# Score products of two attentions from rounded high and low parts, one feed each

## The chip, the cores and the metric

The kernel runs on one core of a Trainium2 chip. The metric is the device time of one execution in microseconds (us); lower is better. A profile of one execution gives the times of single instructions. PE is TensorE (the matrix engine), PEld its loads of stationary operands, DVE is VectorE, ACT is ScalarE, POOL is GpSimd, SPq is the queue in which SyncE issues DMAs.

## The reference

One program computes a whole stack on 2 sequences of 1024 tokens with 128 features in float32: sliding-window attention, a spectral feed-forward layer, a causal attention with rotated keys and queries ("global", the second attention), a banded attention, a location-weighted layer, two expert layers, a causal relu attention, and norms between them. The change is in the global and in the relu attention. Cut to what matters (16 heads of 8 features; the global one has 4 key heads, repeated):

```python
# global: q, k rotated and normed per head
scores = einsum('bhqd,bhkd->bhqk', q, k) / sqrt(HD)
probs = softmax(where(i >= j, scores, -1e30)); out = einsum('bhqk,bhkd->bhqd', probs, v)
# relu
scores = einsum('bhqd,bhkd->bhqk', q, k) / sqrt(D)
att = relu(scores) * causal; att = att / (sum(att) + 1e-9); out = einsum('bhqk,bhkd->bhqd', att, v)
```

## The kernel before

Activations stand transposed: 128 feature rows by 2048 tokens (chunks `c` of 512, `NC` = 4). Each engine has its own hand-written list of instructions; semaphores in the dictionary `q` tie the lists together. The SyncE list issues nearly all DMAs, in order.

**Layout of the heads.** The 128 rows of queries `qd` and keys `kn` (which is the tile `z`, in place) are four blocks of 32 rows, one for each `hd`. A block holds four heads (`g` = 0 to 3) of 8 rows each. To compute the scores of head `g` of each block, VectorE copies the keys with the rows of all other heads set to zero (`group_keys`, the tile `kz`); a score matmul then contracts 32 rows, of which 8 are not zero.

**The causal loop, `causal_attention(a)`**, runs for `a` = AG (global) and AR (relu). It has 8 passes (`PASSES`: sequence `b`, head group `g`) of 9 sets (`SETS`), 72 sets `n` in all. A set is one or two pieces (key tile `t` of 128 keys, a range of queries), 512 query columns wide in sum; the 9 sets of a pass have 12 pieces. For each set PE's list has `scores(n)` and then `values(n - 2)`.

- `scores(n)` is done for two pairs of heads; a pair is a unit `u` = 2n or 2n + 1. For each piece and head there are two matmuls, one for each half of 64 keys, in float32: 32 rows of `kz` by 64 keys stationary, up to 512 columns of `qd` moving. A float32 matmul stands in the trace as two records. A unit writes two PSUM banks; three such slots rotate, so unit `u` waits until unit `u` - 3 has been evicted.
- In AG, ACT evicts both units with an exponential (L957) and DVE masks the diagonal tiles (L1341). In AR, ACT evicts the even unit (L1019), DVE the odd one (L1398 with a mask, L1403 without), and POOL masks ACT's half (L738).
- `values(n)` multiplies the evicted cells with the values: 128 rows by 32 columns stationary, four heads side by side, in float32. It waits for both evictions and for the masks.

**Ahead of the loops.** `normed_heads(AG)` projects, rotates (DVE L1303, L1304, L1307), squares (ACT L912), takes the factor (ACT L919, L922) and multiplies (POOL L700), alternately for queries and keys of a chunk (`m` = 0 to 7). `relu_heads` projects queries and keys and takes their biases with ACT (L997, L1001) and DVE (L1378), and adds the bias of the values with DVE (L1383). Short bursts of bf16 matmuls into an unused bank (`stay_awake`, `bsb`) stand in some gaps. In SyncE's list the second load of the rotation table (1 MB) follows the last rotation product of AG, and then come the loads of the expert layer.

Of the kernel before, what the change touches and what calls it, by code (L numbers as in the profile page):

```python
# [23 lines left out]
F32 = mybir.dt.float32  # L24
BF16 = mybir.dt.bfloat16
BF16_NP = mybir.dt.np(BF16)
ALU = mybir.AluOpType
# [11 lines left out]
G = 4  # L39
# [63 lines left out]
def build(nc, xt, wp, vp, cp, bp, rope_q, rope_k, bias_q, bias_k, out):  # L103
    ctx = ExitStack()
    with ctx:
# [5 lines left out]


        x = sb("x", [P, T], F32)
        hz = sb("hz", [P, G * (S + SL) // 2], F32)
# [8 lines left out]
        rq = sb("rq", [P, G * (S + SL) // 2], F32)  # L123
# [9 lines left out]
        stf = sb("stf", [P, B * G * (S + SL) // 2], F32)  # L133
# [16 lines left out]
        kn = z  # L150
        probs = work[:].rearrange("p (n h s) -> p n h s", n=4, h=G)
# [38 lines left out]
        def by_head(cols):  # L190
            return cols.rearrange("p (h g d) -> p h g d", h=G, g=NG)

        def shared_key(cols):

            return cols.rearrange("p (d g) -> p g d", d=D).unsqueeze(1).broadcast_to([P, G, NG, D])
# [12 lines left out]
        def ch(t, c):  # L208
# [92 lines left out]
            kz=sem("group_keys_ready"),  # L301
            v=sem("heads_values_in_psum"),
# [20 lines left out]
        GLOBAL_COUNTS = dict(mm=8, t=8, rot=8, sq=8, var=8, ln=8, r=8, q=4, kn=4, kz=9, v=4, vf=4, sc=144, ex=144, mk=40,  # L323
# [3 lines left out]
        LOCAL_COUNTS = dict(GLOBAL_COUNTS, sc=32, ex=32, mk=16, pv=16, oe=4, oc=4, o=6)  # L327
        WAS = {a: {k: sum(n.get(k, 0) for n in (WINDOW_COUNTS, GLOBAL_COUNTS, LOCAL_COUNTS)[0:a]) for k in q}
               for a in (AW, AG, AL, AR)}
        s_wd = sem("weights_by_head")  # L330
        s_vz = sem("value_columns_set")
# [175 lines left out]

        def stack_loads(k):
            return 16 * (8 + 7 * (k // 4))
# [19 lines left out]
        def _(sp):  # L529
# [120 lines left out]

            sp.wait_ge(s_pad, 16)
# [18 lines left out]
        def _(pool):  # L670
# [21 lines left out]
            def normed_heads(a):  # L692
                was = WAS[a]
                for m in range(2 * NC):
                    c, rt_ = m // 2, rope_t[:, m % 4]
                    pool.wait_ge(q["r"], was["r"] + m + 1)
                    if m % 2:
# [3 lines left out]
                        .then_inc(q["kn" if m % 2 else "q"], 1)  # L701

# [38 lines left out]
            def dense_weights():  # L741

                pool.wait_ge(s_w, 32)
                for name in DENSE:
                    if name in ("l_wk", "l_wkr"):
                        src = shared_key(w_(name))
                    else:
                        src = w_(name).rearrange("p (g d h) -> p h g d", g=NG, d=D)
# [24 lines left out]
            for c in range(NC):  # L773
                pool.wait_ge(n_r, first_factor(2, c))
                pool.wait_ge(n_z, first(2, c))
                nc.gpsimd.tensor_tensor(ch(h, c), ch(h, c), nsq[:, c], ALU.mult).then_inc(s_h, 1)
            for b in range(B):
# [19 lines left out]
        def _(act):  # L797
# [196 lines left out]
            def relu_heads():  # L994
# [1410 lines left out]
```

## Time and profile before

| | before |
|---|---|
| three executions, us | 990.34, 991.05, 992.68 (median 991.05) |
| profiled execution, span from first to last instruction | 991.2 us |
| PE busy | 940.1 us (95%) |
| DVE, ACT, POOL busy | 533.5, 539.6, 151.8 us |
| granted PE clock, mean | 0.996 of full speed |

The profiled execution's own time is its span of 991.2 us, which lies among the three timed ones. Busy time is time in which at least one instruction of the engine runs, so instructions that overlap count once; the "mean ns" of a group is the length of one.

### The profile page before, as it was taken

How to read it: one execution, taken by the hardware profiler on the slowest of the kernel's cores; microseconds unless marked ns; L12 is line 12 of the kernel's file. 1: busy time of each engine (PE TensorE's matmuls, PEld its weight loads, DVE VectorE, ACT ScalarE, POOL GpSimd, SP SyncE). 2: the span in 40 equal slices, each digit the busy share in tenths (PEclk: the TensorE clock that was granted, in tenths of full speed). 3: DMA queues.
4: the chain of work that ended last, by engine and by line, in shares of the span. 5: the costliest groups of instructions: out<-in, count | busy, mean ns of one | idle time of the engine just before them, and what ended most of it. 6: DMA issues, size and time to landing. Idle time of an engine off the chain costs nothing.

```text
span 991.2 us, 23062 instructions
## 1 busy us (share of the span) xinstructions
PE 940.1 (95%) x10112; PEld 424.8 (43%) x10112; DVE 533.5 (54%) x870; ACT 539.6 (54%) x767; POOL 151.8 (15%) x164
## 2 busy tenths in 40 slices
PE   7789999999999989989999999989999999999998
PEld 4467743433333335754443444434333333443443
DVE  3567646533324266875665455556666666424554
ACT  6044546899999846646666612275555454545121
POOL 3101120501001004220010400001232232005000
PEclk9999999999999999999999999999999999999999
DMA  7744150100000000000000066100000000002651
GB/s 206 209 122 129 33 225 1 44 2 2 2 2 2 2 1 1 4 3 1 0 1 0 18 172 126 31 1 1 2 2 2 2 2 2 0 1 64 154 117 53
DMA packets 16764, 43.18 MB, mean 44 GB/s; under 512 B 4844, under 2 KB 5292, under 8 KB 15244
## 3 DMA queue, kind: packets, MB, share of 16 engines
q1 hardware_dynamic: 15692, 39.51, 15.0%
q10 hardware_dynamic: 972, 2.20, 0.7%
q8 instruction: 80, 1.31, 0.5%
q14 instruction: 20, 0.16, 0.1%
HBM read 36.91 MB, written 4.55 MB: 42 GB/s over the span
## 4 chain that ended last, share of the span: by engine, by line
PE 80%; ACT 9%; DVE 5%; DMA 2%; issue 2%; SPq 1%; ACTq 0%; POOL 0%; DVEq 0%; POOLq 0%
PE ps L1640 79%; ACT nrr L816 1%; ACT nrr L818 1%; DMA stf<-aux 1%; ACT nsq L809 1%; DVE mxq L1258 1%; ACT work L986 1%; ACT work L897 1%; ACT nrr L826 1%; DMA stf<-scr_k 1%; ACT nrr L823 0%; DMA x<-in_x 0%; PE ps L2088 0%; ACT nsq L842 0%; DVE aux L1414 0%
## 5 line engine op out<-in xcount | busy, mean ns | idle before, releaser
L1640 PE MATMUL ps<-rq,stf 32*64 32x512 f32 (+4 forms) x4096 | 197.7, 437 | 5.3 <-ACT work L986 2.3
L1640 PE MATMUL ps<-work,vbuf 64*32 64x128 f32 (+6 forms) x2992 | 186.2, 398 | 2.4 <-ACT work L897 1.2
L1640 PE MATMUL ps<-hz,wsb 128*128 128x512 f32 (+1 forms) x352 | 158.1, 598 | 7.0 <-ACT work L1058 4.4
L957 ACT ACTIVATE work<-ps 128x1024 f32<-128x1024 f32 x144 | 139.4, 1024 | 13.1 <-PE ps L1640 8.7
L1640 PEld LDWEIGHTS ps<-rq,stf 32*64 32x64 f32 x4096 | 88.8, 130 | 110.8 <-issue 79.9
L1019 ACT ACTIVATE work<-ps 128x1024 f32<-128x1024 f32 x72 | 73.6, 1024 | 75.7 <-PE ps L1640 75.7
L1640 PEld LDWEIGHTS ps<-work,vbuf 64*32 64x32 f32 (+1 forms) x2992 | 59.7, 107 | 111.6 <-issue 59.4
L1640 PEld LDWEIGHTS ps<-hz,wsb 128*128 128x128 f32 (+1 forms) x352 | 61.5, 185 | 83.1 <-issue 67.7
L1640 PE MATMUL ps<-bsb 128*64 128x512 bf16 (+1 forms) x378 | 82.2, 386 | 11.4 <-DVE mxq L1258 3.8
L1065 ACT ACTIVATE work<-ps 128x512 f32<-128x512 f32 x48 | 28.7, 597 | 117.2 <-PE ps L1640 117.2
L1341 DVE TENSOR_TENSOR work<-work,csb 128x1024 f32<-128x1024 f32 (+1 forms) x40 | 40.7, 1018 | 96.0 <-ACT work L957 95.6
L1640 PE MATMUL ps<-work,wsb 128*128 128x512 f32 (+1 forms) x176 | 86.9, 602 | 1.0 <-DVE work L1554 1.0
L1403 DVE TENSOR_SCALAR work<-ps 128x1024 f32<-128x1024 f32 (+3 forms) x72 | 68.5, 952 | 24.2 <-PE ps L1640 24.2
L897 ACT ACTIVATE work<-ps 128x512 f32<-128x512 f32 x64 | 37.4, 598 | 65.6 <-PE ps L1640 65.6
L1551 DVE TENSOR_TENSOR work<-ps,work 128x512 f32<-128x512 f32 x48 | 33.2, 692 | 63.8 <-ACT work L1065 40.6
L1640 PE MATMUL ps<-nsq,csb 128*128 128x512 f32 (+3 forms) x152 | 53.5, 531 | 4.8 <-ACT nsq L809 2.1
L1258 DVE TENSOR_REDUCE mxq<-ps 128x4 f32<-128x512 f32 x64 | 42.6, 688 | 24.1 <-PE ps L1640 22.9
L738 POOL TENSOR_TENSOR work<-work,csb 128x512 f32<-128x512 f32 (+1 forms) x40 | 36.4, 911 | 106.6 <-ACT work L1019 106.6
L1640 PEld LDWEIGHTS ps<-work,wsb 128*128 128x128 f32 (+1 forms) x176 | 31.8, 189 | 47.7 <-issue 33.6
L809 ACT ACTIVATE nsq<-ps 128x512 f32<-128x512 f32 x40 | 23.5, 588 | 52.7 <-PE ps L1640 52.7
L719 POOL TENSOR_SCALAR aux<-nsq,csb 128x1024 f32<-128x1024 f32 x8 | 27.9, 3492 | 140.5 <-DVE nsq L1328 109.1
L1398 DVE SCALAR_TENSOR_TENSOR work<-ps,csb 128x256 f32<-128x256 f32 x64 | 24.9, 421 | 30.4 <-PE ps L1640 30.4
(200 smaller groups left out, 1170.0 us busy)
## 6 DMA issues: line engine op xcount, KB each, us to landing
stf<-scr_w SPq DMA_DIRECT2D x32, 256.0 KB, 4.6
stf<-scr_w SPq DMA_DIRECT2D x64, 128.0 KB, 3.3
stf<-scr_q SPq DMA_DIRECT2D x12, 192.0 KB
wsb<-in_w SPq DMA_DIRECT2D x1, 2192.0 KB, 12.9
rq<-in_rq SPq DMA_DIRECT2D x2, 1024.0 KB, 10.4
stf<-scr_k SPq DMA_DIRECT2D x9, 204.0 KB
rq<-scr_k SPq DMA_DIRECT2D x6, 204.0 KB
hz<-scr_k SPq DMA_DIRECT2D x6, 204.0 KB
```

The source lines that it names most:

```text
L719: nc.gpsimd.tensor_scalar(nums[:, b * S:(b + 1) * S], half_out[0][:, b * S:(b + 1) * S], c_("part")[:, 0:1], None, ALU.mult).then_inc(q["s ...
L738: nc.gpsimd.tensor_tensor(cells, cells, c_("keep").unsqueeze(1).unsqueeze(1) .broadcast_to(list(cells.shape)), ALU.mult).then_inc(q["mk"], 1)
L809: nc.scalar.activation(nsq[:, c], bank(c), ACT.Square).then_inc(n_sq, 1)
L897: nc.scalar.activation(prob[:, st, hd], bank(n % 2), ACT.Exp, scale=SCALE).then_inc(q["ex"], 1)
L957: nc.scalar.activation(probs_of(n)[:, 2 * k:2 * k + 2].rearrange("p h s -> p (h s)"), two(slot(2 * n + k)), ACT.Exp, scale=SCALE).then_inc ...
L1019: nc.scalar.activation(probs_of(n)[:, 0:2].rearrange("p h s -> p (h s)"), two(slot(2 * n)), ACT.Relu, scale=SCALE).then_inc(q["ex"], 1)
L1065: nc.scalar.activation(moe[:, 0, f % 2], bank(f % 2), ACT.Silu).then_inc(m_sg, 1)
L1258: nc.vector.tensor_reduce(mxq[:, k % 2, 4 * u:4 * u + 4], bank(4 + m % 2).rearrange("p (t s) -> p t s", t=4), AX.X, ALU.max).then_inc(w_m, 1)
L1341: nc.vector.tensor_tensor(cells, cells, c_("keep").unsqueeze(1).unsqueeze(1) .broadcast_to(list(cells.shape)), ALU.mult).then_inc(q["mk"], 1)
L1403: ins = nc.vector.tensor_scalar(to[:, :, lo:hi], src[:, :, lo:hi], SCALE, 0.0, ALU.mult, ALU.max)
L1551: nc.vector.tensor_tensor(product, bank(2 + f % 2), moe[:, 0, f % 2], ALU.mult).then_inc(m_su, 1)
L1640: return nc.tensor.matmul(o, l, r, start=start, stop=stop, skip_group_check=True)
```

## The change

Float32 queries and keys are each split into a high part (the number rounded to the type float32r) and a low part (what is left). For one head there are then four products: high by high, low by high, high by low, low by low. The 8 rows of a head are stacked four times on the block's 32 rows, once for each product, so that one float32r matmul with all 128 keys stationary gives the sum of all four. The zeros of `kz` are no longer needed.

- **Layout**: the rows of a block are ordered feature first, head second (`by_head`, `shared_key`, `head`, `group`, the rotation tables), so that a head is every fourth row.
- **Parts in AG**: POOL makes the high and low part of the first two query chunks between its multiplications, DVE those of the first two key chunks; the other four chunks follow on POOL (`later_parts`). **In AR**: ACT writes `qd`, the query's high part (again from PSUM) and the key's high part; DVE adds the key's bias, takes the key's low part and adds the bias of the values; POOL takes the queries' low parts. The low parts replace `z` and `qd` in place.
- **Stacks**: for each pass SyncE issues 8 DMAs from on-chip memory to on-chip memory (`load_four`), 32 rows of 4 KB each, into one of two buffers `four`. Pass `k` of 2 or more is loaded once the scores of pass `k` - 2 are done.
- **Removed**: `group_keys` in AG and AR, and half of the score matmuls.
- **AR's entry**: PE projects two chunks and then their values; it waits for all key parts, runs six filling matmuls, waits for the values, runs six more (before: four in all).

```diff
+            def load_four(a, k):
+                was, (b, g) = WAS[a], PASSES[k]
+                cols, rows = slice(b * S, (b + 1) * S), slice(g, P, NG)
+                if k >= 2:
+                    sp.wait_ge(q["sc"], was["sc"] + 2 * NS * (k - 1))
+                for part, high, low, side in (("k", k_high, k_low, 1), ("q", q_high, q_low, 0)):
+                    for kind, src in (("h", high), ("l", low)):
+                        if g == 0:
+                            sp.wait_ge(q[part + kind], was[part + kind] + CB * (b + 1))
+                        for copy in range(2):
+                            i = 2 * copy + (kind == "l") if side else 2 * (kind == "l") + copy
+                            sp.dma_start(four[i:P:4, k % 2, side].bitcast(F32), src[rows, cols].bitcast(F32))\
+                                .then_inc(s_four[k % 2], 16)
...
+            load_four(AG, 0)
             sp.wait_ge(q["t"], WAS[AG]["t"] + 2 * NC)
             rope_load(1)
+            for k in range(1, len(PASSES)):
+                load_four(AG, k)
             shares(0)
+            for k in range(len(PASSES)):
+                load_four(AR, k)
...
+                    if a == AG and m in (1, 3):
+                        query_high(c)
+                    if a == AG and m in (2, 4):
+                        query_low(AG, m // 2 - 1)
...
             def relu_attention():
                 was = WAS[AR]
+                for c in range(NC):
+                    query_low(AR, c)
...
                     nc.scalar.activation(ch(qd, c), bank(c), ACT.Identity, bias=rb[:, 0:1]).then_inc(q["q"], 1)
-                for c in range(NC):
-                    act.wait_ge(q["v"], WAS[AR]["v"] + c + 1)
-                    act.wait_ge(q["kz"], WAS[AR]["kz"] + c + 1)
-                    nc.scalar.activation(ch(kn, c), bank(4 + c), ACT.Identity, bias=rb[:, 1:2])\
-                        .then_inc(q["kn"], 1)
+                    nc.scalar.activation(ch(q_high, c), bank(c), ACT.Identity, bias=rb[:, 0:1]).then_inc(q["qh"], 1)
+                    act.wait_ge(q["kn"], WAS[AR]["kn"] + c + 1)
+                    nc.scalar.activation(ch(k_high, c), ch(kr, c), ACT.Copy).then_inc(q["kh"], 1)
...
+                    if a == AG and m in (3, 5):
+                        key_high((m - 3) // 2)
+                    if a == AG and m in (4, 6):
+                        key_low(AG, (m - 4) // 2)
...
-                    if k + 1 < len(PASSES) and i == 4:
-                        group_keys(AG, *PASSES[k + 1])
...
                 if a == AR:
-                    pe.wait_ge(q["kz"], was["kz"] + 1)
-                    pe.wait_ge(q["kn"], was["kn"] + 1)
-                    stay_awake(4, 4)
+                    pe.wait_ge(q["kh"], was["kh"] + NC)
                     pe.wait_ge(q["kn"], was["kn"] + NC)
+                    stay_awake(4, 6)
                     pe.wait_ge(q["vf"], was["vf"] + NC)
+                    stay_awake(4, 6)
...
                     if i == 0:
-                        pe.wait_ge(q["kz"], was["kz"] + keys_of(a, n // NS))
+                        pe.wait_ge(s_four[k % 2], four_loads(a, k))
...
-                                for half in range(2):
-                                    at = b * S + t * P + HB * half
-                                    ins = mm(bank(slot(u) + hd % 2)[HB * half:HB * (half + 1), off:off + w],
-                                             kz[rows, g, at:at + HB], qd[rows, b * S + q0:b * S + q0 + w])
+                                ins = mm(bank(slot(u) + hd % 2)[:, off:off + w], four[rows, k % 2, 1, t * P:(t + 1) * P],
+                                         four[rows, k % 2, 0, q0:q0 + w])
```

In AR's `relu_heads` DVE's list becomes key 0, low 0, key 1, low 1, value 0, key 2, value 1, key 3, low 2, value 2, low 3, value 3, where `low(c)` waits for the key's high part and for the value matmuls of the chunk.

## Rows read from the trace of the kernel before

**Rows 1.** Groups of the page: instructions by line, count, busy us, mean ns, idle.

```profile
L1640 PE MATMUL ps<-rq,stf 32*64 32x512 f32 (+4 forms) x4096 | 197.7, 437 | 5.3 <-ACT work L986 2.3
```

**Rows 2.** The chain of waits, its two longest pieces: start, us, what.

```profile
194.84 149.52 PE ps L1640 x2215
...
683.33 151.75 PE ps L1640 x2248
```

**Rows 3.** Stretches: length, busy us of PE, PEld, DVE, ACT, POOL, granted clock.

```profile
194.00:346.40 152.40, 151.57 (x2274) 51.35 (x2276) 50.24 (x55) 139.17 (x144) 11.94 (x7) 1.00 0.01 2
346.40:366.00 19.60, 17.09 (x91) 6.50 (x84) 12.15 (x20) 9.54 (x17) 0.00 (x0) 0.91 0.00 1
...
394.00:435.00 41.00, 37.61 (x1339) 28.52 (x1339) 35.30 (x26) 26.90 (x38) 11.37 (x3) 1.00 0.02 4
...
681.00:835.90 154.90, 154.52 (x2321) 52.80 (x2322) 98.92 (x153) 78.13 (x81) 46.38 (x56) 1.00 0.01 2
```

**Rows 4.** Timeline of PE inside the global attention: start, us, instruction.

```profile
249.73 1.15 PE L1640 MATMUL ps<-rq,stf 32*64 32x512 f32 x16
250.82 1.06 PE L1640 MATMUL ps<-work,vbuf 128*32 128x512 f32 x8
251.81 1.24 PE L1640 MATMUL ps<-rq,stf 32*64 32x512 f32 x16
```

**Rows 5.** Timeline of PE: runs of bf16 matmuls, and 32-row matmuls 128 columns wide.

```profile
167.91 1.47 PE L1640 MATMUL ps<-bsb 128*128 128x512 bf16 x6 [1.89 <-DVE work L1304]
...
350.39 0.93 PE L1640 MATMUL ps<-aux,csb 32*128 32x384 f32 x8
351.25 0.82 PE L1640 MATMUL ps<-bsb 128*128 128x512 bf16 x3
```

**Rows 6.** Timeline of ACT inside the global attention.

```profile
252.97 1.94 ACT L957 ACTIVATE work<-ps 128x1024 f32<-128x1024 f32 x2
255.13 3.10 ACT L957 ACTIVATE work<-ps 128x1024 f32<-128x1024 f32 x3 [0.23 <-PE ps L1640]
```

**Rows 7.** Groups by form between 200 and 340 us.

```profile
L957 ACT ACTIVATE work<-ps 128x1024 f32<-128x1024 f32 x132 | 128.0, 1021 | 12.5 <-PE ps L1640 8.2
```

**Rows 8.** The relu attention's evictions: groups of the page.

```profile
L1019 ACT ACTIVATE work<-ps 128x1024 f32<-128x1024 f32 x72 | 73.6, 1024 | 75.7 <-PE ps L1640 75.7
...
L1403 DVE TENSOR_SCALAR work<-ps 128x1024 f32<-128x1024 f32 (+3 forms) x72 | 68.5, 952 | 24.2 <-PE ps L1640 24.2
...
L1398 DVE SCALAR_TENSOR_TENSOR work<-ps,csb 128x256 f32<-128x256 f32 x64 | 24.9, 421 | 30.4 <-PE ps L1640 30.4
```

**Rows 9.** Timeline of DVE at the start of the relu attention.

```profile
684.48 2.36 DVE L1403 TENSOR_SCALAR work<-ps 128x1024 f32<-128x1024 f32 x2 [0.85 <-PE ps L1640]
```

**Rows 10.** Timeline of all engines at the global attention's entry.

```profile
186.16 1.47 POOL L700 TENSOR_TENSOR rq<-work 128x512 f32<-128x512 f32 x1 [2.53 <-ACT work L922]
...
189.09 0.38 SPq L588 DMA_DIRECT2D rq<-in_rq  x1
...
192.07 1.95 PE L1640 MATMUL ps<-rq,stf 32*64 32x512 f32 x24
...
193.74 3.80 ACT L957 ACTIVATE work<-ps 128x1024 f32<-128x1024 f32 x4
```

**Rows 11.** Timeline of all engines at the relu attention's entry.

```profile
677.60 1.95 PE L1640 MATMUL ps<-wsb,hz 128*128 128x128 f32 x16
...
678.53 2.47 DVE L1383 TENSOR_TENSOR vbuf<-ps,wsb 128x512 f32<-128x512 f32 x4
...
681.11 1.95 PE L1640 MATMUL ps<-rq,stf 32*64 32x512 f32 x24 [0.69 <-issue]
```

**Rows 12.** DMA issues by tile: count, size, median us from issue to landing.

```profile
stf<-scr_w SPq DMA_DIRECT2D x32, 256.0 KB, 4.6
stf<-scr_w SPq DMA_DIRECT2D x64, 128.0 KB, 3.3
```

**Rows 13.** Timeline of SyncE's DMA queue, the first expert layer.

```profile
567.41 20.55 SPq L562 DMA_DIRECT2D stf<-scr_w  x16
```

More of the change, by code:

```diff
@@ L24 @@
 F32 = mybir.dt.float32
+F32R = mybir.dt.float32r
 BF16 = mybir.dt.bfloat16
@@ L110, in sem, with again @@
             return ctx.enter_context(nc.semaphore(name))
+        def again(first_of, parts):
+            with ExitStack() as room:
+                tile = room.enter_context(nc.sbuf_tensor(first_of[0], *first_of[1:]))
+            return [tile] + [sb(*part) for part in parts]
         x = sb("x", [P, T], F32)
-        hz = sb("hz", [P, G * (S + SL) // 2], F32)
+        half_room = G * (S + SL) // 2
+        hz, _, k_low, _ = again(("hz", [P, half_room], F32), [("hz_ahead", [P, T], F32), ("k_low", [P, T], F32R),
+                                                             ("hz_behind", [P, half_room - 2 * T], F32)])
         h, z = hz[:, 0:T], hz[:, T:2 * T]
@@ L150, in build @@
         kn = z
+        kr = work[:, 4 * S:4 * S + T]
         probs = work[:].rearrange("p (n h s) -> p n h s", n=4, h=G)
@@ L330, in build @@
         s_wd = sem("weights_by_head")
+        s_four = [sem(f"four_terms_loaded{i}") for i in range(2)]
         s_vz = sem("value_columns_set")
@@ L1375, in relu_heads, with key, low, value @@
                 was = WAS[AR]
-                for c in range(NC):
+                bv = w_("r_bv")
+                def key(c):
                     dve.wait_ge(q["mm"], was["mm"] + 2 * c + 2)
-                    nc.vector.tensor_scalar(kz[:, 0, c * CH:(c + 1) * CH], bank(4 + c), rb[:, 1:2], group_mask(0),
-                                            ALU.add, ALU.mult).then_inc(q["kz"], 1)
-                bv = w_("r_bv")
-                for c in range(NC):
+                    nc.vector.tensor_scalar(ch(kr, c), bank(4 + c), rb[:, 1:2], None, ALU.add).then_inc(q["kn"], 1)
+                def low(c):
+                    dve.wait_ge(q["kn"], was["kn"] + c + 1)
+                    dve.wait_ge(q["kh"], was["kh"] + c + 1)
+                    dve.wait_ge(q["v"], was["v"] + c + 1)
+                    nc.vector.tensor_tensor(ch(k_low, c), ch(kr, c), ch(k_high, c).bitcast(F32), ALU.subtract)\
+                        .then_inc(q["kl"], 1)
+                def value(c):
                     dve.wait_ge(q["v"], was["v"] + c + 1)
@@ L1384, in relu_heads @@
                                             bv.unsqueeze(1).broadcast_to([P, 4, P]), ALU.add).then_inc(q["vf"], 1)
+                key(0)
+                low(0)
+                key(1)
+                low(1)
+                value(0)
+                key(2)
+                value(1)
+                key(3)
+                low(2)
+                value(2)
+                low(3)
+                value(3)
             def relu_attention():
@@ L1843, in relu_heads @@
                 was, n = WAS[AR], N_OF[AR]
-                for c in range(NC + 1):
-                    if c < NC:
+                for c0 in range(0, NC, 2):
+                    for c in (c0, c0 + 1):
                         pe.wait_ge(n_z, 4 * n + c + 1)
```

86 lines of the change are left out of this document (59 added, 27 removed).

## The prediction

> **What bounds the kernel now.** I read four things in this order: the groups of the page, the chain of waits, stretches of the span, and then the timeline inside the loops. The page puts the score matmuls first: 4096 records, 197.7 us of busy time [rows 1]. Their number checks the reading of the loop: 8 passes of 12 pieces, 4 heads, 2 halves and 2 records are 1536 for each causal attention, and the banded attention has the other 1024. The chain of waits shows where time is decided: two pieces of about 150 us on PE, one in each causal attention [rows 2]. The stretches give their lengths, 152.4 us (AG) and 154.9 us (AR), with PE busy throughout at full clock [rows 3]. In AG, ACT is busy for 139.2 of 152.4 us; in AR, no other engine is above 98.9.
>
> Inside AG the order of work on PE repeats: 16 score records start at 249.73, the 8 value records at 250.82, the next scores at 251.81 [rows 4]. So scores take 1.09 us and values 0.99 us of each set. Two numbers explain the size. At 2.4 GHz, the upper of the two clock levels, 512 columns take 0.213 us in one feed. Six bf16 matmuls take 1.47 us and three take 0.82 us, 0.217 us for one more [rows 5]: that is one feed. A float32 set of scores is four feeds, 0.853 us, plus 0.24 us in which the loads and the change from one shape to the other show; values are 0.853 plus 0.14. Hence the eight 32-row tiles of a set already run beside each other.
>
> ACT is the reader's trap. An exponential is 1.02 us long, but two of them take 1.94 and three 3.10 [rows 6]: back to back they start 0.92 us apart, and every second one starts late, released by PE: over 140 us ACT stands idle for 12.5 us [rows 7]. Two starts are 1.84 us, against 2.08 us that PE takes for a set. PE sets the pace of AG too, but ACT stands only 12% behind.
>
> **The change, step by step.**
>
> *Scores.* Each piece and head goes from four records to one, from four feeds to what one float32r matmul costs. No float32r matmul stands in the trace. From below its cost is one feed, 0.213 us, as bf16; from above four, 0.853 us, as float32; one float32 record is two feeds. I take one feed: the operand is reduced in width, as the split into two parts shows it must be, and the bf16 row is the nearest of reduced width. The tiles become 32 rows by 128 columns. The trace has such tiles: eight records of four 32-row tiles, 384 columns in float32, start at 350.39, and the next matmuls at 351.25 [rows 5]. Four of them one after another would be 2.56 us; 0.64 us plus 0.22 us is what side by side gives. So a set of scores costs 0.21 + 0.25 = 0.46 us, and PE has 0.46 + 0.99 = 1.45 us of work in a set.
>
> *AG.* PE's 1.45 us falls below ACT's 1.84 us: ACT becomes the bound. 144 starts at 0.92 us are 132.5 us; I add 2 us for the filling of the slots, 134.5 us against 152.4 us: 18 us less. From above, if scores still took two feeds PE would have 1.66 us, still under ACT; from below nothing passes ACT. DVE has at most 50.2 us here [rows 3] and loses seven `group_keys` that were hidden, worth nothing. The remainder on POOL (`later_parts`, 8 instructions of at most 1.5 us each, as the slowest of its products [rows 10]) is 12 us of a stretch in which POOL has 12 us of work, and it is due only at pass 4, 67 us in.
>
> The Trainium skill says the same from the other side: its page "TensorEngine Tiling (Array Packing)", section "PSUM Bottleneck", holds that faster tiles leave the emptying of PSUM as the bottleneck. By that rule AG ends at ACT's pace, as the sum has it; by PE's work alone AG would fall to 104 us, and the kernel would gain 30 us more.
>
> *AR.* Here each set is evicted by two engines. ACT has one of 1.02 us per set plus the copies, 0.92 us apart. DVE has 68.5 + 24.9 us for 72 sets [rows 8], 1.30 us per set by length; its instructions overlap at their ends as ACT's do (two of a full set take 2.36 us together [rows 9]), so I count 1.2 us per set back to back. PE has 1.45 us and is the bound, but the lists interlock: with three slots, the second unit of a set waits until ACT has evicted the first unit of the set before. After a burst of scores that is about 0.2 us until ACT starts, 1.02 us of eviction and some 0.1 us back, then 0.3 us of scores: 1.6 us, of which values hide 0.99. Where this wait shows, a set takes 1.6 us; where it does not, 1.45. I take 1.53 us: 110 us against 154.9, 45 us less. From below, DVE alone gives 93 us by the length of its instructions (61 us less); from above, 1.6 us throughout gives 115 (40 less). Six `group_keys` leave DVE, whose list is covered by PE's, so again nothing.
>
> *Loads.* A pass needs 8 DMAs of 128 KB. Such a size lands 3.3 us after issue [rows 12]. They overlap: sixteen of 256 KB went out in 20.55 us [rows 13], 1.28 us each although one needs 4.6 to land, which is 204 GB/s. At that rate 1 MB takes 5.1 us and is whole after 8.4. A buffer is free for one full pass, 16.8 us in AG and 13.8 in AR, so the loads are hidden with 5 us to spare in the tighter one. They are on-chip on both sides, which the trace shows only for one of 32 KB; the rate is therefore the open point (second rival).
>
> *AG's entry.* The last part of pass 0 is the low part of query chunk 1. POOL takes it after its product of `m` = 4, which runs 186.16 to 187.63 [rows 10]: 1.3 us more, 188.9. Then two DMAs go out behind the six others, 0.64 us apart at the rate above, and the last lands 3.3 us after its issue, at 193 to 194. Scores start now at 192.07, but the first exponential only at 193.74, behind ACT's own list. Scores of one unit are 0.4 us, so the first exponential falls between 193.7 and 194.8: 0 to 1 us late, and DVE's additional instructions beside POOL's may add another. I take +1. Behind `load_four(AG, 0)` in SyncE's list stands the rotation table, issued at 189.09 now, then about 2 us later; it is needed only by the banded attention, after this one.
>
> *AR's entry.* PE now projects chunks 2 and 3 and only then multiplies their values: the last value matmuls end at about 681.3 instead of 679.5 [rows 11]. DVE still has low 3 and value 3 behind them, about 0.65 us each (four biases take 2.47 [rows 11]), with the key's high part on ACT ahead: 683. Six filling matmuls of 0.217 us follow: 684.3, against 681.11 now. The stacks for pass 0 are issued from about 676 on and whole by 684. I take +3; at worst +5.
>
> *Sum.* 991.2 - 18 - 45 + 1 + 3 = 932.2 us. The profiled span of 991.2 and the median of 991.05 are the same number for this purpose. Predicted: 932 us.
>
> **The rivals.**
>
> *Two feeds for a float32r matmul.* For it speaks that a float32 record is two feeds long. PE then has 1.66 us for a set; AG stays with ACT, AR goes to about 1.75 us a set, 126 us: 29 us less instead of 45. 948 us. Chance 0.07.
>
> *The loads become the bound (ends slower).* If on-chip DMAs of 32 rows did not overlap, each would cost its 3.3 us, 26.4 us for a pass against 19.2 now. Two attentions of 8 passes are 422 us instead of 307: about 1110 us. It decides from 18.9 us for a pass, 2.4 us for one DMA; below 1.7 us for one it costs nothing. Against it stands the row of sixteen issues; for it, that no transfer of this form is in the trace. Chance 0.07.
>
> The Trainium skill's page "DMA: Bandwidth & Descriptors", section "Anatomy of one DMA", gives each DMA a constant part of about 2 us (for the path through GpSimd), mostly the receipt of the last write. If that part were paid once for every DMA in turn, a pass would need some 18 us by an estimate from that page, and most of the gain would be gone. The landing time of 3.3 us agrees with such a constant; the rate of issue shows that it isn't paid in turn.
>
> *The 32-row tiles run one after another.* If two of these 128-column tiles cannot be fed together, four single feeds are 0.85 us, as now: nothing gained, the entries lost. 995 us, slower. Against it, the eight records at 350.39. Chance 0.05.
>
> *The clock falls in AG.* PE will be busy 1.45 of 1.84 us. Had it only half the clock there, its 1.07 us of feeding would double to 2.5 us a set: AG 181 us, 29 more than now, 979 us in sum. The banded attention, PE busy 37.6 of 41 us in short pieces, kept 1.00; 0.91 was granted only between 346 and 366 us, with PE idle 2.5 of 19.6 us [rows 3]. Chance 0.03.
>
> *The forecast* has the remaining 0.78; its own range, from the bounds above, is 912 (AR at DVE's pace, AG 134, no loss at the entries) to 945 (AR 115, AG 140, entries +6).
>
> **How the numbers follow.** 932 us is the likeliest case. The range of 914 to 950 us holds nine tenths of it and the case of two feeds: about 0.78 together. Within 0.2%, about 2 us, is what a measurement of this kernel can't tell from no change. Faster by more: 0.78 + 0.07 + 0.03 = 0.88. Slower by more: 0.07 + 0.05 = 0.12, of which I give 0.01 to no change, where a slow rate of loads happens to cancel the gain.
>
> **What would show it.** Score records: 384 for each causal attention, in bursts whose next values start 0.45 us later. In AG, ACT busy without gaps, exponentials 0.92 us apart, the stretch 134 us; PE idle about a fifth of it at clock 1.00. In AR, a set every 1.5 us, with PE and DVE both nearly full. SyncE's queue waits for scores, never PE for a load except in pass 0. The prediction is wrong if PE waits at the first set of each pass (loads), if a burst of scores takes over 0.6 us (feeds, tiles), if the granted clock in AG leaves 1.00, or if the masks and POOL's parts delay the values so that ACT in AG still has gaps.

## The result and the profile after

| | before | changed |
|---|---|---|
| median of 4 executions, us | 990.69 (988.28 to 992.68) | 934.20 (933.26 to 936.19) |
| profiled execution: own time, span | span 991.2 | 933.26, span 931.5 |
| PE, DVE, ACT, POOL busy, us | 940.1, 533.5, 539.6, 151.8 | 877.6, 531.7, 534.2, 173.5 |
| granted PE clock, mean | 0.996 | 0.990 |

The ratio is 0.943, with a 95% interval of 0.940 to 0.946: 56.5 us faster. 932 us was predicted.

To see where the time went, I cut both traces at the same events: the start of DVE's first rotation product for the global attention (AG), of the first and last exponential, of the first `qd` of the relu attention (AR), and of the first and last of ACT's evictions. Lengths in us:

| | start of the span to first rotation product | to first exponential | exponentials | to first `qd` | to first eviction | evictions | rest |
|---|---|---|---|---|---|---|---|
| before | 166.6 | 27.2 | 151.6 | 325.1 | 11.8 | 149.6 | 159.3 |
| changed | 164.4 | 29.5 | 132.1 | 323.3 | 14.5 | 107.7 | 159.9 |

The loops give 19.5 and 41.9 us, the entries take back 2.3 and 2.7 us; that is 56.4 us, as the difference of the medians. The two profiled spans differ by 59.8 us; the other 3.3 stand in the first, fourth and last columns. The first and fourth hold no part of the two loops or entries and differ between executions: over the profiles of twelve executions, of the changed kernel and of the experiments below, they run from 164.0 to 169.9 and from 322.7 to 325.9. Every execution with its span on record took 1.8 to 2.2 us more than its span. So the profiled execution before, given as its span of 991.2 us, took some 993 us by that, and was not one of the three whose median is 991.05.

The groups of the page that answer to [rows 1, 7, 8] (columns as there):

```profile
L1031 ACT ACTIVATE work<-ps 128x1024 f32<-128x1024 f32 x144 | 132.3, 1501 | 1.4 <-PE ps L1745 1.4
L1745 PE MATMUL ps<-four 32*128 32x512 f32 (+3 forms) x768 | 108.0, 417 | 2.9 <-ACT work L1031 1.1
...
L1093 ACT ACTIVATE work<-ps 128x1024 f32<-128x1024 f32 x72 | 73.6, 1024 | 36.5 <-PE ps L1745 36.4
...
L1510 DVE TENSOR_SCALAR work<-ps 128x1024 f32<-128x1024 f32 (+3 forms) x72 | 68.5, 952 | 5.9 <-PE ps L1745 4.5
```

The score matmuls of both causal attentions are 768 records, 384 each: one record for a piece and head. ACT stands idle for 1.4 us between the exponentials, where it stood idle for 12.5 [rows 7].

The stretches that answer to [rows 3]: length, busy us of PE, PEld, DVE, ACT, POOL, granted clock, share of DMA, GB/s.

```profile
193.90:327.70 133.80, 131.75 (x1134) 49.07 (x1138) 46.18 (x48) 132.36 (x146) 21.35 (x15) 0.96 0.16 63
663.30:775.70 112.40, 111.40 (x1170) 41.46 (x1170) 94.74 (x146) 77.81 (x81) 45.71 (x54) 1.00 0.16 62
```

In AG both PE and ACT now look full. Which of them bounds it is told by the chain of waits between 193 and 330 us: first its shares, then some of its pieces, where before there was one piece of PE [rows 2].

```profile
by line: ACT work L1031 66.5%; issue 25.8%; PE ps L1745 6.8%; DVE work L1429 0.5%; ACT work L993 0.5%; ACT vbuf L1003 0.3%; ACT work L996 0.0%
...
213.68 0.05 issue
213.73 1.78 ACT work L1031 x2
...
250.84 1.34 ACT work L1031
252.19 0.49 issue
```

PE has 6.8% of it, 6.0 us of that in one piece near the start. "Issue" is time in which the engine waited for nothing that the profile shows; nearly all such pieces stand between two exponentials. In AR the chain is still PE's, in two long pieces:

```profile
665.83 84.23 PE ps L1745 x817
750.08 24.73 PE ps L1745 x249
```

PE's timeline in AG, which answers to [rows 4], and ACT's, which answers to [rows 6]:

```profile
251.21 0.91 PE L1745 MATMUL ps<-four 32*128 32x512 f32 x4
252.05 1.06 PE L1745 MATMUL ps<-work,vbuf 128*32 128x512 f32 x8
253.04 0.91 PE L1745 MATMUL ps<-four 32*128 32x256 f32 x8
```

```profile
249.93 7.14 ACT L1031 ACTIVATE work<-ps 128x1024 f32<-128x1024 f32 x7
```

A set takes 1.83 us on PE (251.21 to 253.04). Values still take 0.99 us of it. A burst of four score records has 0.84 us, more than in AR below, because its second pair waits for a slot that ACT has yet to empty: between 200 and 320 us PE's weight loads for the scores wait 41.3 us for ACT's exponentials. Seven exponentials stand without a gap. PE's timeline in AR:

```profile
700.76 0.61 PE L1745 MATMUL ps<-four 32*128 32x512 f32 x4
701.30 1.07 PE L1745 MATMUL ps<-work,vbuf 128*32 128x256 f32 x16
702.30 0.57 PE L1745 MATMUL ps<-four 32*128 32x384 f32 x8
702.80 1.06 PE L1745 MATMUL ps<-work,vbuf 128*32 128x512 f32 x8
...
726.78 0.51 PE L1745 MATMUL ps<-four 32*128 32x512 f32 x4
727.21 1.07 PE L1745 MATMUL ps<-work,vbuf 128*32 128x512 f32 x8
728.21 0.68 PE L1745 MATMUL ps<-four 32*128 32x512 f32 x4
728.82 1.07 PE L1745 MATMUL ps<-work,vbuf 128*32 128x256 f32 x16
```

From one start to the next, scores take 0.54 and 0.50 us and values 1.00: a set every 1.5 us. Later in the loop short and long bursts of scores take turns, here 0.43 and 0.61 us. The 48 bursts that start between 690 and 765 us take 0.43 to 0.67 us, 0.53 in the mean. In those of four records the second pair starts 0.01 us behind the first where the burst is shortest, and 0.19 us behind it where it is longest.

### The profile page after: what moved, and what is told of

The parts are those of the page before. It is cut to its first block, busy times and chain, and to the rows that moved or that the text cites. A ratio compares the mean times of both kernels' runs of the same rounds, so it can differ in the third digit from the quotient of the medians.

```text
span 931.5 us, 18622 instructions
## 1 busy us (share of the span) xinstructions
PE 877.6 (94%) x7816; PEld 411.2 (44%) x7816; DVE 531.7 (57%) x863; ACT 534.2 (57%) x771; POOL 173.5 (19%) x180
## 4 chain that ended last, share of the span: by engine, by line
PE 63%; ACT 20%; DVE 7%; issue 5%; DMA 2%; SPq 1%; POOL 1%; ACTq 0%; DVEq 0%; POOLq 0%
PE ps L1745 62%; ACT work L1031 10%; ACT nrr L890 2%; ACT nrr L892 2%; ACT nsq L883 1%; DMA stf<-aux 1%; DVE mxq L1332 1%; ACT work L971 1%; ACT work L1060 1%; DVE work L1385 1%; DVE work L1381 1%; ACT nrr L900 1%; ACT nrr L897 1%; DVE work L1382 1%; POOL work L719 0%
## 5 line engine op out<-in xcount | busy, mean ns | idle before, releaser
L1031 ACT ACTIVATE work<-ps 128x1024 f32<-128x1024 f32 x144 | 132.3, 1501 | 1.4 <-PE ps L1745 1.4
L1745 PE MATMUL ps<-four 32*128 32x512 f32 (+3 forms) x768 | 108.0, 417 | 2.9 <-ACT work L1031 1.1
L1745 PEld LDWEIGHTS ps<-four 32*128 32x128 f32 x768 | 54.5, 185 | 109.9 <-issue 52.0
L1093 ACT ACTIVATE work<-ps 128x1024 f32<-128x1024 f32 x72 | 73.6, 1024 | 36.5 <-PE ps L1745 36.4
L790 POOL TENSOR_SCALAR aux<-nsq,csb 128x1024 f32<-128x1024 f32 x8 | 29.5, 3684 | 115.9 <-DVE nsq L1416 85.6
L1745 PEld LDWEIGHTS ps<-bsb 128*64 128x64 bf16 (+1 forms) x386 | 26.1, 105 | 36.1 <-issue 8.3
```

Source lines behind the costliest of these rows:

```text
L790: nc.gpsimd.tensor_scalar(nums[:, b * S:(b + 1) * S], half_out[0][:, b * S:(b + 1) * S], c_("part")[:, 0:1], None, ALU.mult).then_inc(q["s ...
L1031: nc.scalar.activation(probs_of(n)[:, 2 * k:2 * k + 2].rearrange("p h s -> p (h s)"), two(slot(2 * n + k)), ACT.Exp, scale=SCALE).then_inc ...
L1093: nc.scalar.activation(probs_of(n)[:, 0:2].rearrange("p h s -> p (h s)"), two(slot(2 * n)), ACT.Relu, scale=SCALE).then_inc(q["ex"], 1)
L1745: return nc.tensor.matmul(o, l, r, start=start, stop=stop, skip_group_check=True)
```

## The experiments

Each was timed beside the kernel before on the same chip. Ratios are to it; the changed kernel has 0.943. The kernel before took 992.5 to 993.5 us on these chips, against 990.69 on the first one, so totals stand some 2 to 3 us above those of the first measurement; that is a part of why several lie above their expected ranges. "AG loop" is the column of exponentials above, "AR loop" that of evictions, from the profile of each. A difference in the total under about 3 us is not told apart by these intervals, but inside a profile the entries and the AR loop repeat to some 0.1 us and the AG loop to 1.1 us, where the granted clock is much the same.

| experiment | median, us | ratio, 95% | first product to first exponential | AG loop | `qd` to first eviction | AR loop |
|---|---|---|---|---|---|---|
| changed | 934.2 | 0.943 (0.940 to 0.946) | 29.5 | 132.1 | 14.5 | 107.7 |
| four feeds, AG | 958.9 | 0.965 (0.963 to 0.967) | 29.6 | 153.7 | 14.5 | 109.0 |
| four feeds, AR | 980.5 | 0.986 (0.985 to 0.988) | 29.5 | 131.4 | 15.1 | 151.8 |
| scores twice | 954.6 | 0.962 (0.959 to 0.966) | 29.5 | 134.1 | 14.8 | 124.7 |
| half values, AR | 923.9 | 0.931 (0.929 to 0.932) | 29.5 | 132.0 | 14.5 | 96.7 |
| loads twice | 938.4 | 0.945 (0.943 to 0.948) | 29.5 | 132.1 | 14.5 | 107.7 |
| filled entry, AG | 937.3 | 0.944 (0.941 to 0.947) | 29.5 | 130.8 | 14.5 | 109.2 |
| low part of one input | 934.6 | 0.941 (0.938 to 0.944) | 29.0 | 132.1 | 14.5 | 107.7 |
| low parts of keys last | 937.0 | 0.944 (0.941 to 0.947) | 28.8 | 132.5 | 14.5 | 107.6 |
| fewer fills, AR | 937.2 | 0.944 (0.941 to 0.947) | 29.5 | 131.4 | 13.1 | 107.7 |
| the three entry edits | 935.7 | 0.941 (0.939 to 0.944) | 28.8 | 130.5 | 13.1 | 110.6 |
| changed, again | 937.7 | 0.944 (0.941 to 0.947) | 29.5 | 132.0 | 14.5 | 109.2 |

**Four feeds in AG.** The stacks and the shape of the tiles stay; the same words are read as float32.

```diff
-                                ins = mm(bank(slot(u) + hd % 2)[:, off:off + w], four[rows, k % 2, 1, t * P:(t + 1) * P],
-                                         four[rows, k % 2, 0, q0:q0 + w])
+                                ks, qs = four[rows, k % 2, 1, t * P:(t + 1) * P], four[rows, k % 2, 0, q0:q0 + w]
+                                if a == AG:
+                                    ks, qs = ks.bitcast(F32), qs.bitcast(F32)
+                                ins = mm(bank(slot(u) + hd % 2)[:, off:off + w], ks, qs)
```

> The changed kernel, but in the global attention alone the score matmuls read the same stacked parts as float32 instead of float32r: the same number of matmuls and the same tiles, loads, parts and waits, four feeds instead of one. Feed theory: PE has 0.853 + 0.24 + 0.99 = 2.08 us in a set again, the attention goes from 133.8 back to about 152 us, total about 952 to 954 us. Rival, shape theory (the gain comes from half as many matmuls, 128 columns instead of 64, and from the masked keys that are gone): most of the gain stays, total below 940 us.

958.9 us; the AG loop takes 153.7 us, 2.2 more than before the change. The group of exponentials on the page:

```profile
L1031 ACT ACTIVATE work<-ps 128x1024 f32<-128x1024 f32 x144 | 139.4, 1022 | 15.4 <-PE ps L1745 12.5
```

ACT has its gaps again, 15.4 us. So neither the tiles of 128 columns nor half the number of matmuls nor the missing `group_keys` are worth anything here: the whole gain of AG is the number of feeds.

**Four feeds in AR.** The same edit with `a == AR`.

> The same in the relu attention alone: float32 there, float32r in the global attention. Feed theory: a set is 2.1 us again, the loop goes from 112.3 back to about 154 us, total about 976 us (973 to 978). Shape theory: most of the gain stays, below 950 us. The six key masks that left VectorE are gone here as well, so if these had bound the relu attention the time would stay near 934.

980.5 us, 2 us above the range; the AR loop takes 151.8 us, again 2.2 more than before. Three feeds less are 44.1 us over the 71 steps from the first eviction to the last: 0.62 us a set, 0.207 us a feed.

**Scores twice.** Every score matmul is issued twice into the same place.

```diff
-                        for t, q0, w, off in SETS[i]:
+                        for t, q0, w, off in 2 * SETS[i]:
```

> Every score matmul of both attentions is issued twice in a row, same operands and same result. It prices a float32r matmul beside others. One feed (0.213 us for 512 columns): PE has 1.45 + 0.21 = 1.66 us in a set; the global attention stays at ScalarE's 1.84 us (0 to 2 us longer), the relu attention grows by 72 x 0.21 = 15 us: total 949 us (945 to 953). Two feeds: PE has 1.45 + 0.43 = 1.88 us in a set, the global attention grows by 3 us or more and the relu attention by 31: total about 970 us. Tiles fed one after another: 72 x 0.85 in each attention, over 1030 us.

954.6 us. The AR loop grows by 17.0 us, 0.24 us a set: a float32r score matmul of 512 columns is one feed (0.213 us at 2.4 GHz) and a little for the load. The AG loop grows by only 2.0 us. PE's timeline in AR:

```profile
700.42 0.75 PE L1745 MATMUL ps<-four 32*128 32x512 f32 x8
701.10 1.07 PE L1745 MATMUL ps<-work,vbuf 128*32 128x384 f32 x16
702.10 0.90 PE L1745 MATMUL ps<-four 32*128 32x512 f32 x8
702.93 1.07 PE L1745 MATMUL ps<-work,vbuf 128*32 128x512 f32 x8
```

Both parts follow: in AG, PE has room for a second set of scores, although it showed 131.75 busy of 133.80 us; in AR it has none. The Trainium skill's page "Perfetto Trace Analysis", section "Identifying the Most-Contended Engine", says that the busy share of matmuls is a poor measure of how near TensorE is to its limit. The trace agrees: 98% busy, and further work that costs 17.0 us in AR costs 2.0.

**Half values in AR.** The widths of the value matmuls are halved, except where they start a sum.

```diff
-                            ins = mm(bank(6 + q0 // CH)[32 * hd:32 * hd + 32, q0 % CH:q0 % CH + w], lhs,
-                                     probs_of(n)[:, hd, off:off + w], g % 2 == 0 and t == 0, False)
+                            v = w // 2 if a == AR and not (g % 2 == 0 and t == 0) else w
+                            ins = mm(bank(6 + q0 // CH)[32 * hd:32 * hd + 32, q0 % CH:q0 % CH + v], lhs,
+                                     probs_of(n)[:, hd, off:off + v], g % 2 == 0 and t == 0, False)
```

> In the relu attention the value matmuls run over the first half of their columns only (all but those of the first key tile of the even head groups, which open the sums), so part of the values is left out. It takes about 0.4 us of PE work from a set and nothing from any other engine. If PE's work bounds the relu attention, it falls from 1.56 us a set until VectorE stops it at 1.2 to 1.3 us: 112.3 to about 93 us, total 915 us (911 to 920). If VectorE bounds it already, under 3 us are gained (931 or more). If the interlock of the three PSUM slots with ScalarE's evictions sets the pace (score burst, eviction, next second unit), the value matmuls lie beside it and 4 to 8 us are gained (926 to 930).

923.9 us, outside all three ranges: the AR loop falls by 11.0 us to 96.7, 1.36 us a set. The halved values fell from 1.00 to 0.57 us; with the sets that keep their width the mean is 0.66, some 24 us less in all. PE's and ACT's timeline show where the rest went:

```profile
699.70 1.10 PE L1745 MATMUL ps<-four 32*128 32x512 f32 x4
700.73 0.64 PE L1745 MATMUL ps<-work,vbuf 128*32 128x256 f32 x8
701.30 0.52 PE L1745 MATMUL ps<-four 32*128 32x512 f32 x4
701.75 0.64 PE L1745 MATMUL ps<-work,vbuf 128*32 128x192 f32 x16
702.32 1.09 PE L1745 MATMUL ps<-four 32*128 32x512 f32 x4
```

```profile
699.23 2.04 ACT L1093 ACTIVATE work<-ps 128x1024 f32<-128x1024 f32 x2 [0.58 <-PE ps L1745]
701.84 2.04 ACT L1093 ACTIVATE work<-ps 128x1024 f32<-128x1024 f32 x2 [0.57 <-PE ps L1745]
```

Every second burst of scores now takes 1.03 us instead of 0.45, as it waits for a slot; ACT evicts in pairs, two sets in 2.61 us; DVE is busy 89.5 of the 97 us from 663 to 760. So PE set AR's pace at 1.52 us, and the slots with their two evicting engines stop it at 1.31 here. Whether it is the slots or DVE alone, at 92% busy, this run does not tell apart. The loop's first microseconds ran at a lower clock (0.50 from 4 to 6 us behind the first eviction), which probably lengthened the 96.7 us by some 1.4, the cost of such a fall in the last experiments.

**Loads twice.** For each of the loads of pass 2 and later, a second DMA of the same size goes out, from on-chip memory to DRAM.

```diff
+                            if k >= 2:
+                                sp.dma_start(spill[4 * side + i, k + len(PASSES) * (a == AR)],
+                                             csb[i:P:4, 0:S]).then_inc(s_spill, 16)
...
```

> From pass 2 on every load of a stack is followed by a second DMA of the same size and rows, from constants on the chip to unused memory, for which nothing waits: 2 MB instead of 1 MB a pass in the same queue. Theory (loads are hidden; 8 issues take 5 us and a pass 14 to 16.6 us): 16 issues take 10 us, the last stack part lands by about 12 us, nothing is lost in the global attention and at most 3 us in the relu attention, total within 3 us of the changed kernel. Rival (the loads are near their bound, or take bandwidth from the engines): PE waits at the first set of each pass, 2 us or more in each of 12 passes, over 20 us lost.

938.4 us, and both loops unchanged to 0.1 us (132.1 and 107.7). The DMA issues of the page (count, size, median us to landing):

```profile
spill<-csb SPq DMA_DIRECT2D x96, 128.0 KB, 2.1
...
four<-k_high SPq DMA_DIRECT2D x32, 128.0 KB, 2.0
```

The stacks are hidden even with 2 MB of DMAs a pass. The added 1 MB goes to DRAM and not to on-chip memory, so stacks of twice the size were not tried.

**Filled entry of AG.** More bf16 matmuls in the gap ahead of the last sums of squares, and three behind each of the first two sets.

```diff
-                        stay_awake(pair(a, m - 2) + 1, 5)
+                        stay_awake(pair(a, m - 2) + 1, 11 if a == AG else 5)
...
+                    if a == AG and n < 2:
+                        stay_awake(6, 3)
```

> At the global attention's entry PE gets more filling matmuls: 11 instead of 5 ahead of the last variance product, and 3 after the scores of each of the first two sets. It changes nothing else. In the changed kernel PE had half the clock from 193 to 203 us, and ScalarE lost about 1.4 us in it. Theory (PE's gaps at the entry cost the clock, and the clock costs ScalarE's supply): the granted clock stays at 1.00 over the entry, the first eight exponentials are 0.92 us apart, 1 to 2 us are gained. Rival (ScalarE is bound anyway and makes it up): within 0.5 us of the changed kernel.

The total does not tell (937.3 us, intervals overlap; AR's loop took 1.5 us more in that execution), but the AG loop does. Ten microseconds from the first exponential on, of the changed kernel, and then of this one:

```profile
193.92:203.92 10.00, 8.65 (x42) 2.26 (x42) 2.32 (x2) 8.61 (x12) 10.00 (x10) 0.53 0.49 193
```

```profile
195.65:205.65 10.00, 9.32 (x74) 3.53 (x73) 2.13 (x2) 10.00 (x14) 10.00 (x10) 1.00 0.51 194
```

In the changed kernel the granted clock there is 0.53 of 2.4 GHz, mostly the lower level of 1.2 GHz: the two-microsecond stretches from 194 to 202 us all show 0.50. With the filling it is 1.00, ACT is idle for 0.2 us instead of 1.4, and the AG loop takes 130.8 us; it takes 131.4 to 132.5 in the eight profiles with the fall and the same work, 132.0 in the mean and 132.1 in the changed kernel's first. The fall stands in the profile of every kernel here whose AG entry has few feeds and no such filling (0.50 to 0.66, nine of them); it is absent where the scores of AG have four feeds, and in the two with the filling.

**Low part of one input.** DVE's low part of the keys in AG is replaced by a product with zero, which reads one operand instead of two.

```diff
-                nc.vector.tensor_tensor(ch(k_low, c), ch(kn, c), ch(k_high, c).bitcast(F32), ALU.subtract)\
-                    .then_inc(q["kl"], 1)
+                nc.vector.tensor_scalar(ch(k_low, c), ch(kn, c), 0.0, None, ALU.mult).then_inc(q["kl"], 1)
```

> At the global attention's entry VectorE writes zeros from one input (the key times 0) in place of the low part of the first two key chunks (key less high part, two inputs), so that part is left out. Number of instructions and waits are the same. In the changed kernel these two take 1.76 us each beside GpSimd, and the sum behind them 1.68. Theory (two-input VectorE instructions and GpSimd block each other, and this, not the DMAs, makes the entry late): 0.5 us each, GpSimd's products back to 1.3 us, the first exponential 1.5 to 2.5 us earlier after the first filling matmuls, total 1 to 2.5 us less. Rival (the entry waits for the DMAs of pass 0): no more than 0.5 us.

934.6 us; the entry is 0.5 us shorter (29.0 us), where 1.5 to 2.5 were expected. The instruction beside POOL's:

```profile
187.77 1.82 POOL L742 TENSOR_TENSOR rq<-work 128x512 f32<-128x512 f32 x1 [1.51 <-ACT work L996]
188.38 1.49 DVE L1396 TENSOR_SCALAR k_low<-hz 128x512 fp32r<-128x512 f32 x1
```

It takes 1.49 us where two inputs took 1.76, and the kernel before has a one-input instruction of that shape in 0.47 us where POOL is idle: it is held up too. So the edit took little of the collision away, and says little about what the rest of it costs.

**Low parts of the keys last.** DVE makes both low parts after its last sum; the loads of the queries' parts go ahead of them.

```diff
...
-                    if a == AG and m in (4, 6):
-                        key_low(AG, (m - 4) // 2)
+                    if a == AG and m == 7:
+                        key_low(AG, 0)
+                        key_low(AG, 1)
```

> At the global attention's entry VectorE takes the low parts of the first two key chunks after its last rotation sum (m = 7) instead of after m = 4 and m = 6, and the loads of a stack go in the order high keys, high queries, low queries, low keys. Theory (VectorE's list, stretched where it and GpSimd hold each other up, makes the entry late by 2.3 us): the last sum is over 2 us earlier, counted from the first filling matmul; the low keys are then the last part to land, so the first exponential comes 1 to 2 us earlier than in the changed kernel (28.15 us after the first filling matmul). Rival (the entry is bound by ScalarE's or PE's chain, or by the loads): under 0.5 us.

DVE's last sum (L1385 in the changed kernel) ends 2.8 us earlier, measured from the first rotation product, but the first exponential starts only 0.7 us earlier (28.8 us), where 1 to 2 were expected:

```profile
193.84 0.73 PE L1747 MATMUL ps<-four 32*128 32x512 f32 x6 [2.62 <-DMA four<-k_low]
...
194.38 1.94 ACT L1032 ACTIVATE work<-ps 128x1024 f32<-128x1024 f32 x2 [1.42 <-PE ps L1747]
```

Now PE waits 2.62 us for the last part of the stacks, whose DMAs go out at 191.19, when DVE has made the low parts; ACT, whose own list is done, stands idle for 1.42 us. DVE's list and the loads are both near the limit: taking one away uncovers the other.

**Fewer fills at AR's entry.** Nine filling matmuls ahead of the wait for the values and none behind, for six and six.

```diff
-                    stay_awake(4, 6)
+                    stay_awake(4, 9)
                     pe.wait_ge(q["vf"], was["vf"] + NC)
-                    stay_awake(4, 6)
```

> At the relu attention's entry the filling matmuls are 9 ahead of the wait for the values and none behind it, instead of 6 and 6. The stack of pass 0 is whole before. Theory (the second six stand on the path): first scores 1.4 us earlier, 1.2 us gained. Rival (the first scores wait for the stack of pass 0 instead, or PE's clock falls): under 0.5 us or a loss.

The entry takes 13.1 us instead of 14.5, about the price of six bf16 matmuls at 0.217 us (1.3 us). The total shows nothing of it (937.2 us).

**The three entry edits together, and the changed kernel again.**

> The edits of three runs together: low keys last with the new order of loads, the additional filling matmuls at the global attention's entry, 9 and 0 instead of 6 and 6 filling matmuls at the relu attention's. Theory: the gains lie at different places and add up, 1 to 2 + 1.3 + 1.2 us: 3.5 to 4.5 us under the changed kernel on this chip. Rival: what is gained at an entry is lost in the loop behind it: under 1.5 us.

> The changed kernel itself, beside the two others on the same chip, as their base. Expected 934 to 938 us, between the 934.2 us of its first measurement and what a chip with a slower kernel before would give.

935.7 and 937.7 us: 2.0 us apart, with overlapping intervals, where 3.5 to 4.5 were expected; so a gain of the three edits is likely and not shown. Their entries and AG loop keep what the single edits gave, but the AR loop takes 110.6 us. The twelve microseconds from 4 before the first eviction of AR to 8 behind it, of the first profile of the changed kernel, of the three edits and of the changed kernel again:

```profile
659.84:671.84 12.00, 10.34 (x87) 3.75 (x85) 9.15 (x14) 6.00 (x6) 3.32 (x5) 1.00 0.25 98
```

```profile
659.55:671.55 12.00, 10.94 (x64) 4.12 (x66) 8.23 (x12) 4.84 (x6) 4.29 (x5) 0.75 0.32 123
```

```profile
662.37:674.37 12.00, 10.35 (x63) 3.14 (x63) 7.99 (x11) 5.00 (x5) 3.32 (x5) 0.86 0.25 98
```

Of the twelve profiles, seven have a clock of 1.00 throughout these microseconds. The other five (four feeds in AG, half values, filled entry, three edits, changed again) have it at 0.50 from 4 to 6 us behind the first eviction, the three edits from 4 to 8. Among the profiles with the same work in AR, the loop takes 107.6 to 107.7 us without the fall (five), 109.0 to 109.2 with it (three) and 110.6 with the longer one: the fall costs 1.4 to 2.9 us. The one kernel had both, clock 1.00 with a loop of 107.7 us and 0.86 with 109.2, and fewer fills alone kept 1.00. What tips it was not found.

## Why the prediction was right, and where it missed

**Bound and feeds: right.** The three feeds were the whole gain of the loops, 0.62 us a set in AR where PE stayed the bound. The rival of two feeds is excluded by the scores issued twice (0.24 us a set), that of tiles one after another by bursts of 0.43 to 0.67 us, which are under the 0.85 us of four single feeds.

**AG: right in size and cause.** 18 us were predicted and 18.6 measured between the same stretches (152.4 to 133.8 us), 19.5 from first to last exponential. The exponentials start 0.924 us apart in the mean (132.1 us over 143 steps) against 0.92 in the sum. PE's own work is far below, as the doubled scores show. The sign by which I meant to see it was wrong: not a fifth of PE's time is idle but 2.05 us of 133.8, since a burst that waits for a slot in its middle is shown busy. The chain and ACT's idle time are the views that tell.

**AR: the set right, the term mis-sized.** 1.53 us a set were predicted and 1.517 measured (107.7 over 71). Both ends of the mix show: with 1.00 us of values the shortest sets take 1.43 us, against 1.45 for PE's work alone, and the longer ones 1.61, against 1.6 for the wait on a slot. That the delay of the second pair is this wait is concluded from its size; the trace names a releaser for little of it. That the mean would lie halfway was taken and not worked out, so there the number came out by luck. But the sum set 72 sets, 110 us, against a stretch of 154.9 us that holds 5.3 us of ends beyond the loop (154.9 - 149.6), and gave the new one none. They are still there, 112.4 - 107.7 = 4.7 us. The gain is 42 us, not 45. With half the values every second burst stands 1.03 us, and the loads of PE's weights there wait 11.2 us for ACT's evictions and 10.7 for DVE's: the interlock of the slots is real, and shows in full where the values are short.

**Loads: right, with the wrong price.** They were hidden and the rival of the serial loads did not come. They land 2.0 us after issue in the median, not 3.3, and go out 0.61 us apart (two in 1.23 us). From pass 2 on a pass is whole 6.3 to 8.3 us after its first issue, against 8.4.

**AG's entry: the cause named wrongly, 1 us predicted, 2.3 measured.** The last load was there at 192.81 us, against the 193 to 194 of the prediction, and did not set the first exponential. Rows of the entry in the changed kernel, which answer to [rows 10]:

```profile
184.49 0.67 DVE L1382 TENSOR_TENSOR work<-ps,rq 128x512 f32<-128x512 f32 x1
185.20 1.82 POOL L742 TENSOR_TENSOR rq<-work 128x512 f32<-128x512 f32 x1 [1.51 <-ACT work L996]
185.20 0.69 DVE L1385 TENSOR_TENSOR work<-work 128x512 f32<-128x512 f32 x1
185.81 1.76 DVE L1396 TENSOR_TENSOR k_low<-hz,k_high 128x512 fp32r<-128x512 f32 x1
...
186.99 1.72 POOL L756 TENSOR_TENSOR q_low<-rq,q_high 128x512 fp32r<-128x512 f32 x1
187.49 0.68 DVE L1381 TENSOR_TENSOR work<-ps,rq 128x512 f32<-128x512 f32 x1
...
188.67 1.26 POOL L742 TENSOR_TENSOR hz<-work 128x512 f32<-128x512 f32 x1
188.80 1.68 DVE L1385 TENSOR_TENSOR work<-work 128x512 f32<-128x512 f32 x1
190.51 0.63 ACT L986 ACTIVATE work<-work 128x512 f32<-128x512 f32 x1 [1.86 <-DVE work L1385]
...
192.81 1.08 PE L1745 MATMUL ps<-four 32*128 32x512 f32 x6 [0.49 <-DMA four<-q_low]
...
193.61 0.44 ACT L1003 ACTIVATE vbuf<-ps 128x32 f32<-128x32 f32 x4
193.92 1.05 ACT L1031 ACTIVATE work<-ps 128x1024 f32<-128x1024 f32 x1
```

The first exponential stands right behind ACT's own list, as before. That list is late because DVE's sums are, and they because four instructions were put between them and some of them take 1.7 us: beside an instruction of POOL, a sum takes 1.68 us and a low part 1.76, and POOL's own 1.72 to 1.82 instead of 1.26. The sum at 185.20, which starts with POOL's instruction, keeps its 0.69 us, and there POOL's is the long one. The kernel before had such collisions too (sums of 1.13 to 1.20 us); now there are more and longer ones. I had noted this collision as something that "may add another" and left it out of the value. The experiment with one input moves it by 0.5 us, still behind ACT's list. With the low parts last it moves by 0.7 us and meets the loads, while ACT is ready 1.4 us sooner still; so DVE's list accounts for about 2.1 of the 2.3 us, and the loads stand close behind it.

The Trainium skill's page "SBUF — State Buffer", section "SBUF: two separate sides", says that VectorE and GpSimd share a pair of ports as an exclusive lock: whichever starts first blocks the other for a whole instruction, where VectorE's has two SBUF inputs or runs in a 2-port mode. The trace agrees: a sum of two SBUF inputs that starts behind POOL's is held (1.68 us), while L1381 and L1382, with one input from PSUM, stay at 0.68 us beside POOL's 1.72. Which clause covers the held one-input form no run here shows.

**The clock: stayed, as predicted, for all but 10 us.** I gave the rival a chance for the whole loop. It came for the first 10 us, after the entry's short bursts and waits, and cost about 1.3 us there (filled entry). Where I looked for it, in the steady loop, PE kept 1.00. A like fall at the start of AR's loop, in five of the twelve profiles, was no rival of mine; it costs 1.4 us or more where it comes.

**AR's entry: right**, 3 us predicted and 2.7 measured, 1.4 of them the last six filling matmuls.

The total came within 2.2 us of the median (934.2 against 932). By the cut traces the loops and entries were to give 59 us and gave 56.4: 3.1 us less in AR and 1.3 us more loss at AG's entry, against 1.5 us more in AG and 0.3 us less loss at AR's entry. So the total is somewhat closer than its largest term, as misses of both signs partly cancelled; the rest is within what executions of one kernel differ by.

## What to carry to other kernels

Price the feeds of a small matmul and the shape around them apart, and then ask of each loop which engine comes next: the same 0.62 us less of PE was worth 42 us in the loop where PE stayed the bound and 19.5 in the one where ACT stood 12% behind. When a loop is priced as sets times length, set it against the loop from first to last event and not against a stretch with its ends. Work moved into an entry costs most where it stands between links of another engine's chain, and a shorter burst of PE there can let the clock fall: look at both.

## What the hardware showed beyond that

Exponentials in a row that never runs dry are recorded as 1501 ns long in the mean, in four-feed AG as 1022, and yet start 0.92 us apart: where ACT is the bound the length of a record is no cost, only the distance of the starts is. DMAs of 128 KB between places on chip land after 2.0 us (the longest of 128 after 5.1), against 3.3 for those of [rows 12] of the same size, and as many again from chip to DRAM cost nothing measurable in either loop. And float32r through tiles of 32 rows by 128 columns feeds four tiles side by side: one more set of 512 columns costs 0.24 us, near the 0.217 us of one bf16 matmul of 512 columns. An instruction of DVE with two SBUF inputs and one of POOL hold each other up: whichever starts first keeps its time (0.69 or 1.26 us), the other takes up to 1.76 or 1.82 us.
